# Recurrent layer with a gated mixture of experts: when loads, gathers and overrides are issued, and who copies and adds in the last stage

### What does this kernel compute?

```python
xn = _layernorm(x)                                   # x: 8 x 4096 x 1024
A = sigmoid(log_A)
B_x = einsum('btd,nd->btn', xn, B_w) + B_b
h = scan(h_t = A * h_{t-1} + B_x_t)
s = einsum('btn,dn->btd', h, C_w) + C_b
logits = einsum('bsh,he->bse', xn, Wr) + br          # E = 8 experts, top 2, softmax -> c
hid = silu(einsum('bsh,ehi->besi', xn, W1)) * einsum('bsh,ehi->besi', xn, W3)   # I = 2048
g = silu(einsum('bse,besh->bsh', c, einsum('besi,eih->besh', hid, W2)))
out = x + s * g
```

### What does the change do?

It does four things. (1) In a pass GpSimd issues the four gathers of the next pass two at a time behind the first two counts, the scatters of the pass before two at a time behind the third and fourth, and waits at the fifth for the next pass's transposes before it issues pieces of the next expert, at the places in `LOADS`. (2) Out-of-bounds pieces are issued in an expert's second pass alone, with a new assignment of the positions if an expert has over 1536 tokens; that adds small VectorE operations in pass 0. (3) In the last stage ScalarE copies the first four products out of PSUM, and VectorE does every fourth addition. (4) Residual buffers go from 20 to 16, and the last pass's rows are scattered tile by tile as each is transposed.

```diff
+LOADS = ({5: (0,), 7: (1,)}, {4: (2,), 5: (3,), 6: (4,)},
+         {4: (5, 6), 5: (7, 8), 6: (9, 10), 7: (11,)})
-NXR = 20
+NXR = 16
+NCP = 4
...
+scp = [ring[:, 6, b * 2048:b * 2048 + 2048].bitcast(F32) for b in range(2)]
+scp += [xT[:, 0, b * 4:b * 4 + 4, :].rearrange("p k n -> p (k n)").bitcast(F32) for b in range(2)]
...
     def n_pc(p, k):
-        return 16 * (PPW * ((NPC * (p // PPW) + k) // NP) + p % PPW + 1)
+        return 16 * (2 * ((NPC * (p // PPW) + k) // NP) + (2 if p % PPW == 2 else 1))
...
         def scatter(p, tiles):
-            gp.wait_ge(s_yt, 64 * (p + 1))
+            if p + 1 < NPOS:
+                gp.wait_ge(s_yt, 64 * (p + 1))
             for t in tiles:
+                if p + 1 == NPOS:
+                    gp.wait_ge(s_ylast[t], 16)
...
             for k in range(8):
                 gp.wait_ge(s_up, n_up(p, 2 * k + 1))
-                if 1 <= p < NPOS - 1 and k < 4:
-                    gather(p + 1, (k,))
-                if p >= 1 and k >= 4:
-                    scatter(p - 1, (k - 4,))
-                if r + 1 < PPW:
-                    weights(p + 1, k, 1)
+                if 1 <= p < NPOS - 1 and k < 2:
+                    gather(p + 1, (2 * k, 2 * k + 1))
+                if p >= 1 and k in (2, 3):
+                    scatter(p - 1, (2 * k - 4, 2 * k - 3))
+                if r == 1:
+                    weights(e, k, 1)
+                if k == 4 and p + 1 < NPOS:
+                    gp.wait_ge(s_xT[(p + 1) % 2], 64 * ((p + 1) // 2 + 1))
                 if e + 1 < E:
-                    if r == 0 and k in (1, 4, 6):
-                        ahead(e + 1, k // 3)
-                    if r == 1 and k in (2, 5):
-                        ahead(e + 1, 3 + k // 5)
-                    if r == 2 and k < 7:
-                        ahead(e + 1, 5 + k)
-            if r + 1 < PPW:
+                    for n in LOADS[r].get(k, ()):
+                        ahead(e + 1, n)
+            if r == 1:
                 for k in range(8, NPC):
                     gp.wait_ge(s_y, n_y(p, 2 * (k - 8) + 1))
-                    weights(p + 1, k, 1)
+                    weights(e, k, 1)
...
         for j in range(NT):
+            if j % 4 == 3:
+                continue
             gp.wait_ge(s_pr, j + 1)
             gp.wait_ge(s_xr[j % NXR], 16 * (j // NXR + 1))
             gp.tensor_tensor(xr[j % NXR], xr[j % NXR], az[j % NAZ], ALU.add).then_inc(s_add, 1)
...
# TensorE, last stage
-            if j >= 4:
+            if j >= 4 + NCP:
                 pe.wait_ge(s_pr, j - 3)
+            elif j >= 4:
+                pe.wait_ge(s_cp, j - 3)
...
# VectorE, last stage
-            ve.wait_ge(s_s, j + 1)
-            ve.tensor_tensor(az[j % NAZ], az[j % NAZ], ps[:, (j % 4) * 1024:(j % 4) * 1024 + 1024],
-                             ALU.mult).then_inc(s_pr, 1)
+            if j < NCP:
+                ve.wait_ge(s_cp, j + 1)
+                state = scp[j]
+            else:
+                ve.wait_ge(s_s, j + 1)
+                state = ps[:, (j % 4) * 1024:(j % 4) * 1024 + 1024]
+            ve.tensor_tensor(az[j % NAZ], az[j % NAZ], state, ALU.mult).then_inc(s_pr, 1)
+            if j % 4 == 3:
+                ve.wait_ge(s_pr, j + 1)
+                ve.wait_ge(s_xr[j % NXR], 16 * (j // NXR + 1))
+                ve.tensor_tensor(xr[j % NXR], xr[j % NXR], az[j % NAZ], ALU.add).then_inc(s_addv, 1)
...
# ScalarE, ahead of its last stage
+        for j in range(NCP):
+            ac.wait_ge(s_s, j + 1)
+            ac.wait_ge(s_up, n_up(NPOS - 1, NIT - 1))
+            ac.activation(scp[j], ps[:, j * 1024:j * 1024 + 1024], AF.Copy).then_inc(s_cp, 1)
```

More of the change, by code:

```diff
@@ L67, in build_program @@
     cf[:, 8:16] = 1.0
-    cf[:, 16:40] = np.arange(NPOS)
-    cf[:, 40:64] = np.arange(NPOS) // PPW
+    cf[:, 16:32] = np.arange(16) % E
     cf[:, 64:320] = (np.arange(256) % 32 != 0)
@@ L107, in build_program @@
     nmr = sbuf("nmr", [128, NT], F32)
-    sm = sbuf("sm", [128, 544], F32)
+    sm = sbuf("sm", [128, 672], F32)
     par = sbuf("par", [128, 128], F32)
@@ L111, in build_program @@
     gidx = sbuf("gidx", [128, UNITS], I32)
-    widx = sbuf("widx", [128, 2, NPOS], U32)
+    widx = sbuf("widx", [128, 2, E], U32)
     ntab = sbuf("ntab", [128, NPOS + 1], I32)
@@ L154, in build_program @@
     one8 = con[:, 8:16]
-    posi = con[:, 16:40]
-    xdef = con[:, 40:64]
+    win16 = con[:, 16:32]
     rmask = con[:, 64:320]
@@ L162, in build_program @@
     m1, m2, dd = [sm[:, i * 32:(i + 1) * 32] for i in range(3)]
-    rr, R, CB, Dv, slotf, q64, EI = [sm[:, 96 + i * 64:160 + i * 64] for i in range(7)]
+    rr, R, CB, Dv, slotf, q64, EI, CS, TH = [sm[:, 96 + i * 64:160 + i * 64] for i in range(9)]
     unitf, lanef = R, CB
-    pn, pN, pq, pcum, pbase, pt = [par[:, i * 8:(i + 1) * 8] for i in range(6)]
+    pn, pN, pq = [par[:, i * 8:(i + 1) * 8] for i in range(3)]
+    pt = par[:, 40:48]
+    pbase, ph, pg, psb, pth = [par[:, 80 + i * 8:88 + i * 8] for i in range(5)]
+    pcum2 = par[:, 24:40]
+    wcmp = sm[:, 544:672]
+    gcum, scum = par[:, 24:32], par[:, 32:40]
     fl = par[:, 48:49]
@@ L169, in build_program @@
     n0 = par[:, 52:53]
-    xs = par[:, 56:80]
+    xs = par[:, 56:72]
     wcw = ring[:, 11:13, :].rearrange("p s (k n) -> p (s k) n", n=D)
     hs_slot = [13, 14, 7, 8, 9, 10, 13, 14]
-    xr_slot = [15, 16, 0, 1, 2, 3, 4, 5, 6]
-    xr = [ring[:, xr_slot[b // 2], (b % 2) * 2048:(b % 2) * 2048 + 2048].bitcast(F32) for b in range(NXR - 2)]
-    xr += [xT[:, 0, b * 4:b * 4 + 4, :].rearrange("p k n -> p (k n)").bitcast(F32) for b in range(2)]
+    xr_slot = [15, 16, 0, 1, 2, 3, 4, 5]
+    xr = [ring[:, xr_slot[b // 2], (b % 2) * 2048:(b % 2) * 2048 + 2048].bitcast(F32) for b in range(NXR)]
+    scp = [ring[:, 6, b * 2048:b * 2048 + 2048].bitcast(F32) for b in range(2)]
+    scp += [xT[:, 0, b * 4:b * 4 + 4, :].rearrange("p k n -> p (k n)").bitcast(F32) for b in range(2)]
     yt = [xT[:, 1, b * 4:b * 4 + 4, :].rearrange("p k n -> p (k n)") for b in range(2)]
@@ L210, in build_program @@
     s_s, s_a, s_z, s_g, s_pr, s_add = [sem(n) for n in ("s_s", "s_a", "s_z", "s_g", "s_pr", "s_add")]
+    s_addv, s_cp = sem("s_addv"), sem("s_cp")
+    s_ylast = [sem(f"s_ylast{t}") for t in range(4)]
     s_out = [sem(f"s_out{b}") for b in range(NXR)]
@@ L226, in n_nt, with added @@
         return NK * g + nt + 1
+    def added(eng, j):
+        if j % 4 == 3:
+            eng.wait_ge(s_addv, j // 4 + 1)
+        else:
+            eng.wait_ge(s_add, j + 1 - (j + 1) // 4)
     def drive_bank(n):
@@ L273, in rows @@
                     yrow[:, t, :].rearrange("p (d c) -> p d c", c=128),
-                    yT[:, t, :, :].rearrange("p d c -> p (d c)")).then_inc(s_yt, 16)
+                    yT[:, t, :, :].rearrange("p d c -> p (d c)")).then_inc(
+                        s_yt if p + 1 < NPOS else s_ylast[t], 16)
         def load_res(j):
@@ L279, in load_res @@
                 sp.wait_ge(s_out[b], 16)
-            elif j >= NXR - 2:
-                sp.wait_ge(s_up, n_up(22, NIT - 1))
             sp.dma_start(xr[b], x_d[j * 128:(j + 1) * 128, :]).then_inc(s_xr[b], 16)
@@ L296, in store @@
         def store(j):
-            sp.wait_ge(s_add, j + 1)
+            added(sp, j)
             sp.dma_start(out_d[j * 128:(j + 1) * 128, :], xr[j % NXR]).then_inc(s_out[j % NXR], 16)
@@ L328, in sync_program @@
             if p == 23:
-                load_res(NXR - 2)
-                load_res(NXR - 1)
-                for k in range(8):
+                for k in range(7):
                     sp.wait_ge(s_up, n_up(23, 2 * k + 1))
@@ L358, in first, with weights @@
                          wall_d[k * 128:(k + 1) * 128, :]).then_inc(s_pc[slot(0, k)], 16)
-        def weights(p, k, which):
+        def weights(e, k, which):
             gp.indirect_dma_start(
-                out=ring[:, slot(p // PPW, k), :], out_offset=None,
+                out=ring[:, slot(e, k), :], out_offset=None,
                 in_=wall_d[:, :],
-                in_offset=bass.IndirectOffsetOnAxis(ap=widx[:, which, p:p + 1], axis=0),
+                in_offset=bass.IndirectOffsetOnAxis(ap=widx[:, which, e:e + 1], axis=0),
                 element_offset=k * 128 * PIECE,
                 bounds_check=last_weight, oob_is_err=False,
-            ).then_inc(s_pc[slot(p // PPW, k)], 16)
+            ).then_inc(s_pc[slot(e, k)], 16)
         def ahead(e, k):
@@ L376, in ahead @@
                     gp.wait_ge(s_y, n_y(last, 2 * (pk - 8) + 1))
-            weights(PPW * e, k, 0)
+            weights(e, k, 0)
         def gather(p, tiles):
@@ L775, in totals_a @@
             ve.tensor_tensor(pn[:, 0:1], pn[:, 0:1], pt[:, 0:1], ALU.subtract).then_inc(s_tot, 1)
+            ve.wait_ge(s_tot, 11)
+            ve.tensor_scalar(pn[:, 0:1], pn[:, 0:1], float(CAP), float(2 * CAP), ALU.add, ALU.max).then_inc(s_tot, 1)
         def totals_b():
-            ve.wait_ge(s_tot, 11)
+            ve.wait_ge(s_tot, 12)
```

(93 more changed lines are left out.)

### What did one profiled run look like?

The page is one execution under the profiler, slowest core; times in us unless marked ns, Lnnn a source line. Parts: engine busy times, 40 slices in busy tenths (PEclk is TensorE's granted clock), DMA queues, the critical chain, the costliest instruction groups (busy, mean ns, idle before and its releaser), DMA issues.

```text
span 1899.2 us, 26316 instructions; the slowest of 8 cores (1807.6 to 1899.2 us)
## 1 busy us (share of the span) xinstructions
PE 1699.0 (89%) x11010; PEld 1051.2 (55%) x11019; DVE 540.5 (28%) x838; ACT 486.9 (26%) x726; POOL 584.8 (31%) x524
## 2 busy tenths in 40 slices
PE   2767997998999899899999599979999869998897
PEld 1432634665666566566666366646677646664332
DVE  4556783221111211121111111211122201220665
ACT  4550200222222222222222122212222212221553
POOL 0001002431432333143323232423244303411786
PEclk9878998998999999999999899989999989999899
DMA  9774926898669856987899969877969994565995
GB/s 255 211 211 102 175 79 136 105 152 149 115 108 182 146 90 109 186 104 113 99 181 95 87 105 195 102 85 134 179 118 112 110 153 113 120 191 170 300 404 185
DMA packets 286006, 283.26 MB, mean 149 GB/s; under 512 B 242354, under 2 KB 242610, under 8 KB 271296
## 3 DMA queue, kind: packets, MB, share of 16 engines
q0 software_dynamic: 57360, 138.59, 42.3%
q1 hardware_dynamic: 228240, 142.85, 36.9%
q10 hardware_dynamic: 288, 0.14, 0.0%
HBM read 696.64 MB, written 58.72 MB: 398 GB/s over the span
## 4 chain that ended last, share of the span: by engine, by line
PE 51%; DMA 18%; SPq 12%; issue 10%; POOL 6%; ACT 1%; DVE 1%; POOLq 0%; DVEq 0%; ACTq 0%
PE ps L557 16%; PE ps L566 16%; PE ps L591 11%; SPq L261 11%; DMA xT<-xg 7%; PE ps L492 7%; DMA xg<-xnd,gidx 5%; POOL ring L458 5%; DMA ring<-x 3%; DMA yd<-yrow,sidx 2%; DMA yrow<-yT 2%; PE ps L494 1%; SPq L272 1%; ACT ring L969 1%; POOL ring L361 0%
## 5 line engine op out<-in xcount | busy, mean ns | idle before, releaser
L557 PE MATMUL ps<-xT,ring 128*128 128x0 bf16 x3072 | 521.4, 314 | 87.0 <-DMA xT<-xg 82.0
L919 DVE TENSOR_TENSOR hT<-sil,ps 128x512 bf16<-128x512 f32 x384 | 264.0, 688 | 1159.7 <-PE ps L566 1095.1
L566 PE MATMUL ps<-xT,ring 128*128 128x0 bf16 x3072 | 517.6, 312 | 0.0
L591 PE MATMUL ps<-hT,ring 128*128 128x0 bf16 x3072 | 454.4, 310 | 12.7 <-issue 12.2
L557 PEld LDWEIGHTS ps<-xT,ring 128*128 128x128 bf16 x3072 | 303.6, 99 | 242.3 <-DMA xT<-xg 85.9
L997 ACT ACTIVATE sil<-ps 128x512 f32<-128x512 f32 x384 | 229.1, 597 | 797.3 <-PE ps L557 736.4
L591 PEld LDWEIGHTS ps<-hT,ring 128*128 128x128 bf16 x3072 | 301.4, 98 | 161.7 <-issue 13.6
L566 PEld LDWEIGHTS ps<-xT,ring 128*128 128x128 bf16 x3072 | 304.1, 99 | 151.5
L361 POOL DMA_INDIRECT ring<-wall,widx x276 | 275.2, 997 | 285.9 <-PE ps L591 199.4
L381 POOL DMA_INDIRECT xg<-xnd,gidx x96 | 96.5, 1006 | 499.7 <-PE ps L566 444.7
L1005 ACT ACTIVATE yT<-ps 128x512 bf16<-128x512 f32 x192 | 114.4, 597 | 443.9 <-PE ps L591 406.5
(11 more groups left out here) (171 smaller groups left out, 588.3 us busy)
## 6 DMA issues: line engine op xcount, KB each, us to landing
ring<-x SPq DMA_DIRECT2D x62, 512.0 KB, 9.3
out<-ring SPq DMA_DIRECT2D x30, 512.0 KB, 8.2
ring<-wall POOLq DMA_DIRECT2D x12, 1024.0 KB
xnd<-ring SPq DMA_DIRECT2D x32, 256.0 KB, 7.7
ring<-hsd SPq DMA_DIRECT2D x8, 1024.0 KB, 12.0
xT<-yd SPq DMA_DIRECT2D x16, 512.0 KB, 9.2
xg<-yd SPq DMA_DIRECT2D x16, 512.0 KB, 9.0
ring<-wall,widx POOLq DMA_INDIRECT x276
```

Of the source, the lines that this page charges most:

```text
L557: ins = pe.matmul(og, ring[:, k_, k * 256 + off:k * 256 + off + 128], xT[:, p % 2, k, :].shape_from_register(cols), start=(k == 0), stop=( ...
L566: ins = pe.matmul(ou, ring[:, k_, c0:c0 + 128], xT[:, p % 2, k, :].shape_from_register(cols), start=(k == 0), stop=(k == NK - 1))
L591: ins = pe.matmul(oy, ring[:, k_, i * 256 + off:i * 256 + off + 128], hT[:, i, :].shape_from_register(cols), start=(i == 0), stop=(i == NI ...
L919: ve.tensor_tensor(hT[:, i, :], sil[:, i % 2, :], bank[2 + i % 2], ALU.mult).then_inc(s_h, 1)
```

### How long did it take before?

| | |
|---|---|
| time, median of 3 runs (lowest to highest) | 1881.22 us (1868.58 to 1885.39) |
| the profiled execution's own time | 1900.98 us |
| its span, slowest core (core 3) | 1899.2 us |
| spans of all cores | 1807.6 to 1899.2 us |
| mean granted TensorE clock, core 3 / all cores | 0.950 / 0.950 to 0.969 |
| busy share PE, VectorE, ScalarE, GpSimd | 89%, 28%, 26%, 31% |
| software DMA queue (gathers, scatters, weight pieces) | 138.59 MB, 42.3% of 16 engines' span |
| hardware DMA queue of the sync engine | 142.85 MB, 36.9% |
| DMA in slices 38, 39, 40 of 40 | 300, 404, 185 GB/s |

### What was expected?

The prediction took TensorE, with its waits for late columns, to bound the passes, and TensorE and GpSimd's additions the last stage: 1881 - 60 - 10 + 2 = 1813 us, range 1785 to 1850.

### Did it help?

The edit saved 4.4% of the run time.

The changed kernel took 1833.85 us in the median of four runs (1794.0 to 2050.83) against 1883.31 us (1868.58 to 1907.52). The ratio to before is 0.9557, 95% interval 0.945 to 0.9663: about 83 us less.

A forecast was written before the change was run, and what follows sets the result against it.

The forecast's parts named there:

- last-stage step: Last stage: ScalarE's four copies free the banks and GpSimd does 8 fewer additions; counted as 10 us less.
- the passes' term: Expert passes: with the next pass's columns half a pass early, 60 of 72.9 us of TensorE waits go.
- 2 us of pass 0: Pass 0: the small routing operations added there may cost 2 us.
- The columns were late because of loads ahead of them: Expert passes: transposes filling xT, short when alone, were slow among weight loads; TensorE stood 72.9 us in 10 waits.
- The overrides that go moved no data and were off the path: Expert passes: the dropped out-of-bounds weight pieces move nothing and delay nothing; no gain was counted for them.
- TensorE's stall of 15.4 us: Last stage: TensorE stood with four products in full banks until VectorE began; the copies remove up to 15.4 us.
- GpSimd's additions: Last stage: 32 additions of 3.3 us run about as long as TensorE's work; 8 fewer take 27 us from GpSimd.
- the 16 tiles: Last stage: it now loads 16 residual tiles where it loaded 12; named as a load, without its own time.
- The forecast's strongest way to be slower: Expert passes: crowded loads stretch row transposes, so stalls of some 20 us return at seven expert changes: 1905 us; slower 0.04.
- seven crowded loads: Second half of each third pass: seven loads need 41 us, first late piece wanted about 60 us after issue; no new wait.

### Why was the prediction right in its direction, and which of its steps failed?

The forecast was 1813 us, as 60 us less in the passes, 10 us less in the last stage and 2 us more in pass 0. Measured: about 1795 us, 83 us less by the ratio. The main cause was named rightly: loads of the next expert's weights no longer run ahead of the transposes that fill xT, TensorE's input. The last-stage step failed, one sentence on the out-of-bounds pieces was wrong, and the passes' term was too small. The two wrong terms err in opposite directions, some 24 us and some 16 us in the means of the cores, and that they partly cancel in the sum is luck. No run separates the 2 us of pass 0.

**The columns were late because of loads ahead of them: right, and this is the cause.** Before, the four transposes that fill xT took the sync queue 20 to 44 us in nine of the passes and TensorE stood 82.0 us for them, on the slowest core; after, they take 5 to 9 us and no core waits. The test that decides it puts only the next expert's loads back to their old places and drops the wait for the transposes ahead of them, in a kernel with everything else of the passes changed and the old last stage. The ratio to before goes from 0.9474 to 1.0008 (0.9955 to 1.0061), sets of transposes take up to 46 us, and the cores wait 43 to 72 us for xT again. That kernel ran on another chip than the one with 0.9474; a kernel beside it on its own chip, with the loads at their new places but fewer residual buffers, had 0.9518. Gathering earlier does not replace it. Whether the places alone or the wait alone would do is not shown.

**60 us for the passes: mis-sized; it measured 84 us in the mean of the cores and 108.6 us between the slowest cores of the profiled executions**, of which the one before was a long one (1900.98 us against a median of 1883.31). The forecast counted 60 of 72.9 us of waits, read in a window from 480 us on that left 9 us out (82.0 in all), and put the faster products behind each stall into the range alone. The rows of the slowest cores show both terms: 84.9 us less idle time of the three product lines and 24.8 us less busy time for the same products, with the granted clock of the stretch from 480 to 1100 us going from 0.97 to 1.00 of 2.4 GHz. A stall here costs its length and 0.29 of it more (in the means of the cores 65.7 and 18.2 us, 0.28). It also has to be counted on the slowest core of eight: how much a core stood for xT ranged from 28.6 to 96.1 us before, and the spans with it from 1807.6 to 1899.2 us; after, the spans lie within 18 us.

**"The overrides that go moved no data and were off the path": the second half is wrong.** These are the out-of-bounds weight pieces. They land nothing, and the software queue counts nearly no bytes for them (138.59 MB against 138.54 MB); the page's HBM line counts 2.1 MB read for each (696.64 MB against 495.31 MB). Issued in one pass less of each expert and with nothing else changed, the kernel is 1.7% faster (0.9831, 0.9767 to 0.9895) and the cores' waits for xT fall from 63.0 to 48.5 us in the mean. Whether the reads do it or the 1.0 us of GpSimd that each piece takes to issue, no run separates. With the new load order alone and all the pieces kept it is 3.1% faster, with both 5.3% (0.9474). With the new order no core waits for xT with the pieces or without them, and the four cores of one die gain nothing more by dropping them (1759.1 to 1769.4 us with, 1763.7 to 1773.6 without). On the other die ScalarE stands up to 10 us at a time, with its input ready, and the cores end 30 to 50 us later. That the pieces set this off is not shown: such stalls stand in the changed kernel's trace too, on the same die and with one set of pieces gone (core 5: ScalarE 39.5 us in 10 waits, where it is 96.0 us in 23 with all the pieces). What ScalarE waits for the profile does not name; it stays open.

**10 us less in the last stage: failed, it measured 6.4 us more (6.3 in the mean of the cores).** The forecast took TensorE's stall of 15.4 us and GpSimd's additions for the bound. ScalarE's copies did let TensorE make four more tiles, and then it stood 21 us in the same full banks. The copies also made VectorE slower to get to those banks: three of its four products of a copied tile took 3.4 us, beside GpSimd's additions, where a product out of PSUM took 1.2 us (core 5, lines of VectorE and GpSimd, start us and us):

```profile
1652.73 3.33 POOL L473 TENSOR_TENSOR ring<-ring,hT 128x1024 f32<-128x1024 f32 x1 [1.16 <-DVE hT L1018]
1653.77 3.37 DVE L1018 TENSOR_TENSOR hT<-hT,xT 128x1024 f32<-128x1024 f32 x1
...
1665.29 6.63 POOL L473 TENSOR_TENSOR ring<-ring,yT 128x1024 f32<-128x1024 f32 x2 [4.75 <-DVE yT L1018]
1666.33 1.21 DVE L1018 TENSOR_TENSOR yT<-yT,ps 128x1024 f32<-128x1024 f32 x1
```

Behind both bounds was a third, the traffic. In the middle of the stage every DMA engine is busy, at a rate that the products do not set. Core 3 after, three stretches of 20 us in the last stage (length, then PE, PEld, DVE, ACT, POOL, granted clock, DMA share, GB/s):

```profile
1665.00:1685.00 20.00, 20.00 (x85) 7.22 (x83) 9.78 (x9) 6.29 (x6) 10.00 (x3) 1.00 0.99 328
1685.00:1705.00 20.00, 17.74 (x74) 6.49 (x74) 10.50 (x10) 8.38 (x8) 9.97 (x3) 1.00 1.00 323
1705.00:1725.00 20.00, 18.76 (x80) 6.93 (x78) 12.28 (x11) 8.61 (x9) 9.98 (x3) 1.00 1.00 320
```

At such a rate the four residual tiles that the stage now loads in addition, 2.1 MB, cost 2.1 MB / 324 GB/s = 6.5 us. Put into a kernel with the old last stage, only the change from 20 to 16 residual buffers makes the stage 6.7 us longer (173.3 us against 166.6 us, means of eight cores, on two chips; on its own chip a kernel with 20 buffers and the old order of loads took 168.0 us), and the copies and VectorE's additions on top of it change the mean by 0.6 us (173.9 us). The forecast had seen the 16 tiles and named them, and gave them no price. Whether it is the bytes or the later start of those loads that costs the 6.7 us, no run separates; the size fits the bytes. Traffic alone did not bound the old stage: it took 166.6 us with all cores in it at 323 to 334 GB/s and 167.7 us where cores had up to 413 GB/s. With the old passes the new last stage cost nothing (1.0033, 0.9959 to 1.0107; 167.3 us against 167.7), and there the slowest core had more bandwidth (417 GB/s for part of the stage).

**The forecast's strongest way to be slower did not come.** It was that seven crowded loads stretch the row transposes and these the columns. One set of row transposes in three does take 17 to 25 us (5 to 7 us otherwise), but the columns behind it in the queue take 5 to 9 us, and no core waits for them.

### What carries over to other kernels?

When a short transfer on the path shares DMA engines with long ones that have slack, order the issues so that the short one goes first, and gate the long ones on its landing: here that edit is the whole 5%. Do not take a transfer for free because it lands nothing: here 96 of them cost 1.7% with the old order of loads. Count buffers that a change takes away as loads moved into the stage that follows, here 6.7 us. A stage in which two engines look like the bound should be checked for DMA share and GB/s before work is moved between them: at a share of 0.99 to 1.00 moving it gained nothing.

### What did the runs show of the hardware?

The rate at which a core can move data in the last stage depended on one other core. Before, core 3 went from 327 to over 400 GB/s at nearly the same DMA share, in the stretch in which core 2 ran dry. Each core's times count from its own first instruction; that the cores start together is taken for granted here. Core 3 (columns as above):

```profile
1791.00:1811.00 20.00, 20.00 (x85) 7.30 (x83) 7.66 (x8) 7.02 (x7) 12.17 (x4) 1.00 0.99 327
1811.00:1831.00 20.00, 20.00 (x84) 7.33 (x84) 12.77 (x11) 10.48 (x10) 16.71 (x5) 1.00 1.02 409
```

Core 2 in the same stretches of its own span:

```profile
1791.00:1811.00 20.00, 20.00 (x85) 7.41 (x84) 15.59 (x12) 13.83 (x13) 18.18 (x7) 1.00 0.94 307
1811.00:1831.00 20.00, 20.00 (x84) 7.21 (x82) 9.58 (x8) 5.38 (x5) 15.65 (x5) 1.00 0.38 146
```

Core 1 was still in its last stage then and moved 395 GB/s from 1811 to 1831 us, as core 0 ran dry (165 GB/s). That it is pairs that share, and not a die, is seen where core 4 had run dry (98 GB/s from 1791 to 1807 us): core 5 rose to 401 GB/s and core 6 of the same die did not.

```profile
1791.00:1807.00 16.00, 16.00 (x68) 5.94 (x68) 10.63 (x9) 9.36 (x10) 13.43 (x5) 1.00 0.99 401
...
1791.00:1807.00 16.00, 15.84 (x67) 5.79 (x67) 7.25 (x6) 7.12 (x7) 11.20 (x4) 1.00 1.02 327
```

The first line is core 5, the second core 6. After the change all cores are in the stage together and core 3 stays at 320 to 328 GB/s from 1665 to 1745 us.

The Trainium skill, "HBM Reference", section "Specifications (TRN2)", says that two cores share a memory domain's bandwidth, that a core streaming alone measures about 425 GB/s and that each of a pair gets about 358 GB/s when both stream. The traces agree in kind and lie lower: 401 to 413 GB/s beside a core that runs dry, 320 to 328 GB/s with both in the stage. The same section of the Trainium skill advises to measure a DMA-bound change with both cores of the pair active. The last stage fits that: its new form cost nothing that can be told where the cores of a pair ended 10 to 49 us apart, and 7 us where they ended 2 to 9 us apart.

A set of DMA transposes suffers from loads beside it: the same four took the sync queue 5.3 to 8.6 us in the changed kernel, where the loads wait for them, and up to 46 us among the 1 MB pieces (before and with the loads at their old places).
